# A Strassen down product on eight cores: where the partial sums are added, and the order of two loads in one queue

### What does this kernel compute?

```python
xn = _layernorm(x, axis=-1)                      # x: 4 x 2048 x 4096
s  = einsum('bsk,nk->bsn', xn, w_masked)         # weight 4096 x 4096, 32 x 32 blocks masked
g  = einsum('th,ih->ti', xn, w_gate) * s_gate    # 11008 x 4096
u  = einsum('th,ih->ti', xn, w_up) * s_up
h  = silu(g) * u
d  = einsum('ti,hi->th', h, w_down) * s_down     # 4096 x 11008
return x + s * silu(d)
```

### What does the change do?

In passes 1 and 2 the two VectorE additions of partial sums that go into C11 and C22 (`m2 - pt` and `m1 + pt`) move from behind the combination after product 2 to behind the C12 addition, after product 4. The wait for `pt` now stands before the C21 addition. In the queue of pass 2 the load of the next tile's `pt` is issued before the loads of this tile's `st` and `xt`, except for the first tile, where the order stays.

```diff
@@ sync engine's queue
                     pload(UD + 16 * c)
                     for i in (5, 6):
                         hload(c, i)
-                    for v in range(16):
+                    if c == 2:
+                        sxload(UD + 32)
+                    pload(UD + 16 * c + 1)
+                    for v in range(1, 16):
+                        if v < 15:
+                            pload(UD + 16 * c + v + 1)
                         if c == 2:
                             sxload(UD + 32 + v)
-                        if v < 15:
-                            pload(UD + 16 * c + v + 1)
@@ VectorE
                     ve.tensor_tensor(m1[:, :], m1[:, :], m2[:, :], ALU.subtract).then_inc(r1, 1)
-                    if ps >= 1:
-                        w = n - UD - 15
-                        ve.wait_ge(pt_ld, 16 * w)
-                        ve.wait_ge(r1, n + 1)
-                        ve.tensor_tensor(m2[:, :], m2[:, :], pt[:, 0:512], ALU.subtract).then_inc(q2, 1)
-                        ve.tensor_tensor(m1[:, :], m1[:, :], pt[:, 1536:2048], ALU.add).then_inc(r2, 1)
...
                     if ps >= 1:
                         ve.wait_ge(prod, 7 * n + 4)
+                        ve.wait_ge(pt_ld, 16 * (n - UD - 15))
                         ve.wait_ge(o_st[n % 2], 16 * ((n - UD) // 2))
                         ve.tensor_tensor(o[:, 1024:1536], bank(n, 0)[:, :], pt[:, 1024:1536],
                                          ALU.add).then_inc(d21, 1)
...
                         ve.tensor_tensor(o[:, 512:1024], bank(n, 1)[:, :], pt[:, 512:1024],
                                          ALU.add).then_inc(d12, 1)
+                        ve.tensor_tensor(m2[:, :], m2[:, :], pt[:, 0:512], ALU.subtract).then_inc(q2, 1)
+                        ve.wait_ge(r1, n + 1)
+                        ve.tensor_tensor(m1[:, :], m1[:, :], pt[:, 1536:2048], ALU.add).then_inc(r2, 1)
                     if ps == 2 and n > UD + 32:
                         fin_add(n - 1)
```

### Where does the old version spend its time?

The page is one execution under the profiler, slowest core; times in us unless marked ns, Lnnn a source line. Parts: engine busy times, 40 slices in busy tenths (PEclk is TensorE's granted clock), DMA queues, the critical chain, the costliest instruction groups (busy, mean ns, idle before and its releaser), DMA issues.

```text
span 3779.4 us, 47241 instructions; the slowest of 8 cores (3754.0 to 3779.4 us)
## 1 busy us (share of the span) xinstructions
PE 3580.8 (95%) x16495; PEld 1631.1 (43%) x16592; DVE 2152.3 (57%) x2562; ACT 520.0 (14%) x808; POOL 341.1 (9%) x548
## 2 busy tenths in 40 slices
PE   3999999999999999999999999997999799979987
PEld 2444444444444444444444444443444244424433
DVE  7555555655665555554555577773444255535666
ACT  5111111111111111111111111110111000001111
POOL 6000000000000000000000000000100001100000
PEclk9999999999999999999999999999999899989999
DMA  7787777777777777765556455558666878898997
GB/s 209 153 153 148 153 142 149 151 149 147 148 151 150 151 144 153 151 127 104 106 106 120 104 198 201 200 180 225 133 135 134 238 174 186 186 259 204 227 232 201
DMA packets 168903, 622.14 MB, mean 165 GB/s; under 512 B 15712, under 2 KB 54240, under 8 KB 143328
## 3 DMA queue, kind: packets, MB, share of 16 engines
q0 software_dynamic: 77184, 270.57, 44.1%
q1 hardware_dynamic: 43056, 250.37, 21.8%
q10 hardware_dynamic: 48432, 98.18, 7.0%
HBM read 791.42 MB, written 98.17 MB: 235 GB/s over the span
## 4 chain that ended last, share of the span: by engine, by line
PE 82%; DMA 11%; DVE 3%; issue 1%; POOL 1%; another core or an unknown queue 1%; SPq 1%; ACT 0%; DVEq 0%; POOLq 0%; ACTq 0%
PE bk L335 82%; DMA pt<-ptd 6%; DMA H<-hcd 3%; POOL xn L279 1%; DVE ot L578 1%; DVE ot L569 0%; DMA xs<-x 0%; DMA mk<-mask 0%; DMA wts<-hwt 0%; DVE m L615 0%; SPq L238 0%; DVE ot L636 0%; DMA xt<-xT 0%; PE bk L296 0%
## 5 line engine op out<-in xcount | busy, mean ns | idle before, releaser
L335 PE MATMUL bk<-X,S 128*128 128x512 f16 x8160 | 1788.0, 380 | 10.1 <-DVE S L536 10.1
L335 PEld LDWEIGHTS bk<-X,S 128*128 128x128 bf16 x8160 | 798.9, 98 | 966.9 <-issue 16.4
L536 DVE TENSOR_TENSOR S<-raw,raw 128x2048 bf16<-128x2048 bf16 (+2 forms) x750 | 882.0, 1186 | 397.3 <-PE bk L335 330.2
L335 PE MATMUL bk<-H,S 128*128 128x512 bf16 x3365 | 772.7, 387 | 89.0 <-DMA H<-hcd 55.1
L335 PE MATMUL bk<-X,raw 128*128 128x512 f16 x3264 | 721.1, 379 | 0.0
L335 PEld LDWEIGHTS bk<-H,S 128*128 128x128 bf16 x3440 | 340.6, 99 | 514.1 <-issue 126.8
L335 PEld LDWEIGHTS bk<-X,raw 128*128 128x128 bf16 x3264 | 319.4, 98 | 385.1
L662 DVE TENSOR_TENSOR m<-bk,m 128x512 f32<-128x512 f32 x150 | 103.2, 688 | 454.2 <-PE bk L335 454.2
L335 PE MATMUL bk<-H,raw 128*128 128x512 bf16 x1354 | 315.1, 389 | 23.6 <-DMA H<-hcd 22.2
L559 DVE TENSOR_REDUCE red<-mk 128x32 f32<-128x1024 int32 x128 | 152.9, 1215 | 288.1 <-DMA mk<-mask 288.1
L399 ACT ACTIVATE m<-bk 128x512 f32<-128x512 f32 x150 | 88.7, 591 | 1315.3 <-PE bk L335 1301.0
(11 more groups left out here) (61 smaller groups left out, 1034.2 us busy)
## 6 DMA issues: line engine op xcount, KB each, us to landing
raw<-hwg POOLq DMA_DIRECT2D x172, 512.0 KB, 9.7
raw<-hwu POOLq DMA_DIRECT2D x172, 512.0 KB, 6.7
mk<-mask SPq DMA_DIRECT2D x128, 512.0 KB, 9.1
wts<-hwt SPq DMA_DIRECT2D x64, 1024.0 KB, 6.4
raw<-hwd POOLq DMA_DIRECT2D x128, 448.0 KB, 10.2
hcd<-hc ACTq DMA_DIRECT2D x43, 896.0 KB, 4.7
ptd<-ot ACTq DMA_DIRECT2D x32, 1024.0 KB, 6.3
pt<-ptd SPq DMA_DIRECT2D x32, 1024.0 KB, 13.3
```

Source lines behind the costliest of these rows:

```text
L335: ins = te.matmul(bank(n, s)[:, :], A[:, k * 128:(k + 1) * 128], B[:, k * 512:(k + 1) * 512], start=(k == 0 and i in (0, 1, 2, 6)), stop=( ...
L536: ve.tensor_tensor(S[o % 4][:, 0:k], raw[slot(n, b0)][:, 0:k], raw[slot(n, b1)][:, 0:k], ALU.add if sg > 0 else ALU.subtract).then_inc(s_o ...
```

### How fast was the old version?

| what | value |
|---|---|
| median of three runs | 3778.55 us (3776.64 to 4460.57) |
| profiled execution: its time, its span | 3780.98 us, 3779.4 us (core 6) |
| TensorE matmul busy | 3580.8 us, 95% of the span |
| VectorE, ScalarE, GpSimd busy | 57%, 14%, 9% |
| mean granted TensorE clock of the profiled core | 0.985 |
| chain that ended last | TensorE 82%, DMA 11% (`pt` 6%, `H` 3%), VectorE 3% |

### What was predicted before the run?

In the third pass TensorE, nearly the limit, waits 29.8 us for weight sums behind a 23.8 us queue round. Against the full 29.8 us stood the DMA share of 0.98; 20 us off gave 3758 us, between 3742 and 3778.

### Did it help?

The kernel now needs 0.5% less time.

The changed kernel took 3760.89 us (median of 7 runs) against 3778.55 us before (median of 7, too). The ratio is 0.995 with a 95% interval of 0.9938 to 0.9962: about 18 us, or half a per cent, faster, and clear of the noise. In some executions of either kernel part of the cores ran at a lower granted clock and took longer (up to 4468 us); every ratio here leaves these out.

A forecast was written before the change was run, and what follows sets the result against it.

The forecast's parts named there:

- no change beyond 2%: Whole kernel: within 2% at a chance of 0.97, faster by over 2% at 0.01, slower by over 2% at 0.02.
- closed round: Third pass, queue and VectorE: partial sums land behind residual tiles, VectorE work follows before the next request; 23.8 us a round.
- The moved additions: Third pass, VectorE: the additions of C11 and C22, 1.3 us, fit into product 5 behind product 4.
- the round through the queue shrinks to some 17 to 19 us and no longer binds: Third pass: all three transfers land about when partial sums did; the residual has about 5 us of work behind it, not 9.
- The allowance for the DMA: Third pass: DMA share 0.98 at 239 GB/s; if transfers can't go denser, a round stays at 22 to 23 us.
- The way to a slower kernel: Third pass: residual tiles arrive late, holding VectorE's queue 1.5 us more in each of 15 rounds: 3801 us.

### Why was the prediction right, and where a step of it was off?

**The outcome.** Forecast were 3758 us and no change beyond 2%; measured were 3760.89 us and a ratio of 0.995 (0.9938 to 0.9962). The main cause is the order of loads in the sync engine's queue: that order alone, without the moved additions, took 3756.23 us (ratio 0.994, 0.9926 to 0.9954), and the moved additions alone took 3779.68 us (0.9997, 0.9985 to 1.0009), no gain.

**What bound the kernel: right.** The forecast read a closed round from the timeline of the third pass: the partial sums are asked for behind 1.5 MB of residual tiles, land 15.5 us later, and VectorE then has two additions, the C21 and C12 additions and the finishing of the tile before to do, before it can ask again and before the weight sum for the next tile's product 2. Put ahead of the residual tiles, the partial sums landed after a median of 11.4 us instead of 15.0 us (on the slowest core; 11 to 12 against 14 to 15 on all eight), and TensorE's waits for weight sums on it fell from 29.8 to 12.8 us. With the partial sums issued no earlier than before, but still ahead of the residual tiles, the kernel took 3763.91 us (0.9962): the place in the queue alone keeps 0.38% of the 0.60%.

**The moved additions: right.** The forecast gave them no gain of their own, and held that 1.3 us of them fits behind product 4. Alone they only carried VectorE's wait for the partial sums (97.2 us in 12 waits) to the next addition.

**The step that was off: "the round through the queue shrinks to some 17 to 19 us and no longer binds".** That sum let all three transfers land about 15.5 us after the first request. In the timeline of the changed kernel the partial sums are asked for at 3565.01 us, and the addition of the residual, now the last of the three, starts 22.9 us later. From its own issue to its landing the residual had a median of 19.4 us, where it had 8.9 us before. So the round still closes through the queue, only by way of the residual: it leaves at 3567.59, its addition starts at 3587.94, and the next residual leaves at 3590.75, 23.2 us later, with a wait of TensorE of 1.55 us behind it. Some 48% of the chain that ended last in this pass lies in residual transfers, where 61% lay in those of the partial sums before. With 15 of the 16 residual loads left out, the waits for weight sums were gone on every core, a round took 21.3 us on the slowest core and the kernel 3739.96 us. Whether the residual costs time by its bytes or by its place at the end is open, since that kernel takes both away.

**The allowance for the DMA: right in size, its reason not shown, and the total in part luck.** Against the full 29.8 us of TensorE's waits the forecast set a DMA share of 0.98, and held that a round, the time of one tile in this pass, may stay at 22 to 23 us and the gain at 20 us. Rounds went from 23.3 to 22.2 us over all cores, where the matmuls alone take 21.15 us (the forecast had 21.4 to 21.8). That the share is what held them there no run shows: a late residual alone could do it too, and 305 GB/s stand at the same share of 0.98 in a stretch of 5.9 us before the change, against 239 GB/s over 90 us (which transfers fill either stretch was not compared). On the slowest core the span fell by 20.1 us: 17.0 us of waits less; 4.3 us less in products that ran at a lower clock right after a long wait (8.8 us in four of them before, 4.5 us in two after); 1.3 us less behind the last matmul; and 3.5 us lost ahead, since there the third pass's steady matmuls began at 3405.94 instead of 3402.49 us, a start that differs by more than that between the cores of one run. That is 19.1 us of the 20.1. So the waits gave 3 us less than the 20 us forecast, and the clock, which the forecast left out, gave 4.3 us: the two errors nearly cancelled.

**The way to a slower kernel** was seen in part: the residual did arrive late and held VectorE for 15.1 us in 9 waits. The kernel was not slower for it than before: in the timeline only 3.7 us of VectorE's time lay between the start of the residual's addition and the weight sum, where 8.3 us had lain behind the arrival of the partial sums.

### What carries over to other kernels?

In a queue that feeds several single-buffered tiles, put first what is wanted first: what counts is how much work stands between a transfer's landing and the instruction that the bottleneck engine waits for, so the last place belongs to the transfer with the least work behind it. When one round through a queue is relieved, work out the next round through the same queue, with the transfers' times as the new order will have them, not as the old trace shows them. And when the DMA share is near 1 in a stretch, expect less than the latency sum promises: here 17.0 of 29.8 us of waits went. But such a share does not say by itself how much less; with it this case showed 239 GB/s in one stretch and 305 GB/s in another.

### What did the runs show of the hardware that was not expected?

The place in the queue changed the time of the same transfer about twofold. The 1 MB of residual took 8.9 us (median, third pass) ahead of the partial sums and 19.4 us behind them; the 1 MB of partial sums took 15.0 us behind the 1.5 MB of the two residual tiles, 11.4 us ahead of them, and 8.7 us ahead of them when all three were issued together. The Trainium skill, page "DMA: Bandwidth & Descriptors", section "Queues, rings and completion order", says that the descriptors of one such queue are consumed in ring order on each DMA engine; these landings agree with it.

A long wait of TensorE cost more than its length. In the kernel before, the seven waits for weight sums of 1.1 to 2.8 us were followed by a product of 14 matmuls in 3.18 us; after each of the four waits of 4.2 to 4.8 us the product took 1.7 to 2.8 us longer, at a granted clock of 0.53 to 0.65. One of them, with what the engine did before it: a stretch of steady matmuls at a granted clock of 1.00, then 4.19 us of waiting, then the product (columns as in the stretches above).

```profile
3514.00:3527.00 13.00, 12.89 (x60) 5.93 (x61) 3.52 (x6) 0.72 (x1) 1.58 (x3) 1.00 1.04 255
3533.68:3539.57 5.89, 5.89 (x15) 2.07 (x16) 4.63 (x6) 1.69 (x3) 0.53 (x1) 0.53 0.98 305
```

The granted clock of the product is 0.53, nearly the lower of the two levels (1.2 GHz); the product behind it had 1.00 again. On the slowest core this was 8.8 us on top of the 29.8 us of waits before the change, and 4.5 us on top of 12.8 us after it, behind waits of 2.98 and 3.62 us.
